# Attention and mixture-of-experts block: the attention stage's units written out instead of looped

### What is the reference?

```python
xn = _layernorm(x, axis=-1)
s = _L0_attn_ref(xn, L0_attn_Wq, L0_attn_Wk, L0_attn_Wv, L0_attn_Wo, L0_attn_rel_emb)
g = _silu(_L0_ffn_ref(xn, L0_ffn_router_weight, L0_ffn_gate_up_proj, L0_ffn_down_proj))
x = x + s * g

# _L0_attn_ref
q = q * cos + _rotate_half(q) * sin
k = k * cos + _rotate_half(k) * sin
bias = rel_emb[buckets].transpose(2, 0, 1)[None]
scores = jnp.einsum('bhqd,bhkd->bhqk', q, k) / sqrt(HD) + bias
scores = jnp.where(causal, scores, jnp.float32(-1000000000.0))
attn = jax.nn.softmax(scores, axis=-1)
ctx = jnp.einsum('bhqk,bhkd->bhqd', attn, v)
return ctx @ Wo

# _L0_ffn_ref, for each expert
gate, up = jnp.split(h @ gu.T, 2, axis=-1)
out = jax.nn.silu(gate) * up @ dp.T
return (acc + w[:, None] * out, None)
```

### What does the change do?

Every engine's program of stage c is written out for all units, START (-3) to 31, with constants in place of the loop registers. The helper that ran a loop is left as a plain Python loop, the table of plans has an entry for every unit, and GpSimd's own loop goes as well. Nothing else is changed.

```diff
-        plans = {u: plan(u) for u in [*range(START, 1), 1, NU - 3, NU - 2, NU - 1]}
+        plans = {u: plan(u) for u in range(START, NU)}
...
-        def run(eng, body):
-
-            for u in range(START, NG):
+        def run(body):
+
+            for u in range(START, NU):
                 body(u, u // NG, u % NG)
-            with eng.Fori(1, B - 1) as i:
-                for j in range(NG):
-                    body(i * NG + j, i, j)
-            for j in range(NG):
-                body(NU - NG + j, B - 1, j)
...
-            run(sp, body)
+            run(body)
...
-            run(pe, body)
+            run(body)
...
-            run(v, body)
+            run(body)
...
-            run(act, body)
+            run(body)
...
             pool.wait_ge(yrow_ready, 4)
-            body(0)
-            body(1)
-            with pool.Fori(2, NU - 3) as u:
-                body(u)
-            for u in range(NU - 3, NU):
+            for u in range(NU):
                 body(u)
             norm(NU - 1)
```

### What does the profiler show before the change?

The page is one execution under the profiler, slowest core; times in us unless marked ns, Lnnn a source line. Parts: engine busy times, 40 slices in busy tenths (PEclk is TensorE's granted clock), DMA queues, the critical chain, the costliest instruction groups (busy, mean ns, idle before and its releaser), DMA issues. The chain is left out here.

```text
span 2111.7 us, 41982 instructions
## 1 busy us (share of the span) xinstructions
PE 1761.2 (83%) x10133; PEld 941.6 (45%) x10134; DVE 1513.8 (72%) x4710; ACT 1056.6 (50%) x2307; POOL 952.2 (45%) x1018
## 2 busy tenths in 40 slices
PE   4352699999996898998898899899889889988767
PEld 3351366666664343444444344444344444442255
DVE  5565233333436899898899889889899888989445
ACT  1010233333332366766676666576667667666522
POOL 2776211111115356556456556546545655553200
PEclk8555799999997799999999999999999999999889
DMA  5775333322223443443363353344345344433099
GB/s 180 253 275 195 130 112 105 107 91 86 88 82 53 55 83 69 72 83 65 62 100 55 69 96 57 68 88 70 62 82 81 52 89 73 64 64 59 26 321 326
DMA packets 178699, 219.04 MB, mean 104 GB/s; under 512 B 60567, under 2 KB 136602, under 8 KB 176460
## 3 DMA queue, kind: packets, MB, share of 16 engines
q1 hardware_dynamic: 159308, 164.84, 36.1%
q0 software_dynamic: 19200, 51.93, 7.0%
HBM read 95.70 MB, written 76.69 MB: 82 GB/s over the span
## 5 line engine op out<-in xcount | busy, mean ns | idle before, releaser
L1274 ACT ACTIVATE c_prob<-c_ps 128x512 f32<-128x512 f32 (+2 forms) x1248 | 646.2, 568 | 250.9 <-DVE c_ps L1213 226.3
L1076 PE MATMUL c_ps<-c_qst,c_kst 99*128 99x512 bf16 (+3 forms) x1536 | 437.7, 337 | 38.2 <-ACT c_prob L1274 25.1
L1213 DVE TENSOR_TENSOR c_ps<-c_ps,att_bias 128x240 f32<-128x240 f32 (+2 forms) x896 | 379.7, 437 | 109.9 <-PE c_ps L1076 100.9
L1057 PE MATMUL c_ps<-c_kst,c_qst 96*128 96x512 bf16 (+3 forms) x1536 | 419.6, 341 | 35.8 <-issue 18.8
L1183 DVE CUSTOM_DVE_ANT_1 c_ps<-c_ps,att_biasT 128x512 f32<-128x512 f32 x600 | 408.0, 707 | 17.0 <-PE c_ps L1057 14.3
L1087 PE MATMUL c_ps<-c_prob,c_vst 128*32 128x512 f32 (+3 forms) x3072 | 330.0, 502 | 44.4 <-ACT c_prob L1274 42.6
L1076 PEld LDWEIGHTS c_ps<-c_qst,c_kst 99*128 99x128 bf16 x1536 | 135.4, 98 | 393.9 <-ACT c_prob L1274 197.6
L589 PE MATMUL b_ps<-ffn_wgu,b_xT 128*128 x544 | 258.4, 598 | 0.8 <-ACT b_xT L637 0.4
L673 DVE SCALAR_TENSOR_TENSOR b_ga<-b_th,b_ps 128x256 f32<-128x256 f32 x136 | 57.2, 421 | 275.5 <-ACT b_th L644 275.5
L562 POOL DMA_DIRECT2D tiles_y<-b_y x136 | 73.5, 540 | 349.4 <-DVE b_y L686 349.0
L1057 PEld LDWEIGHTS c_ps<-c_kst,c_qst 96*128 96x128 bf16 x1536 | 140.0, 99 | 173.1 <-DVE c_mp L1183 51.8
(11 more groups left out here) (142 smaller groups left out, 2223.5 us busy)
## 6 DMA issues: line engine op xcount, KB each, us to landing
c_qst<-c_part SPq DMA_DIRECT2D x192, 128.0 KB, 4.6
c_kst<-c_part SPq DMA_DIRECT2D x192, 128.0 KB, 5.8
b_xt<-queue_x SPq DMA_DIRECT2D x136, 128.0 KB, 2.1
tiles_y<-b_y POOLq DMA_DIRECT2D x136, 128.0 KB, 2.2
a_xb<-in_x SPq DMA_DIRECT2D x8, 1024.0 KB, 6.3
xT<-a_xT SPq DMA_DIRECT2D x8, 1024.0 KB, 12.0
att_xT<-xT SPq DMA_DIRECT2D x8, 1024.0 KB, 5.8
gate<-c_z SPq DMA_DIRECT2D x32, 256.0 KB
```

Of the source, the lines that this page charges most:

```text
L1057: ins = M.matmul(bank[:, c:c + keys], qst[0:KROWS, j % NG, h, qt * P:(qt + 1) * P], kst[0:KROWS, j % NG, h, k0:k0 + keys], start=True, sto ...
L1076: ins = M.matmul(st_ps[q % NS][:, at:at + e - c], kst[0:KROWS + MROWS, j, h, kt * P:(kt + 1) * P], qst[0:KROWS + MROWS, j, h, kt * P + c:k ...
L1213: V.tensor_tensor(near, near, bias[:, j * G + h:j * G + h + per, 0:w], ALU.add).then_inc(biased, 1)
L1274: nc.scalar.activation(prob[:, at:at + per, c:e], st_ps[q % NS][:, 0:per * (e - c)].rearrange("p (h k) -> p h k", h=per), ACT.Exp).then_in ...
```

### What were the times without the change?

| what | value |
|---|---|
| median of 3 runs | 2109.18 us (2105.81 to 2114.02) |
| the profiled execution's own time | 2113.51 us |
| its span in the profile | 2111.7 us |
| TensorE (PE) busy | 1761.2 us, 83% |
| VectorE (DVE) busy | 1513.8 us, 72% |
| ScalarE (ACT) busy | 1056.6 us, 50% |
| GpSimd (POOL) busy | 952.2 us, 45% |
| mean granted TensorE clock | 0.921 of full speed |
| instructions on record | 41982 |

### What was predicted before the run?

TensorE and VectorE, both busy about 90% in the attention stage, bound each other, so pauses delay the end. Five turns of 4.6 us plus 1.5 us for the exit, 24 us, and a small part of 6 us gave 2084 us, range 2073 to 2099.

### Faster or slower?

Change in run time: -1.1%.

| | before | written out |
|---|---|---|
| median | 2111.39 us (2105.81 to 2114.02) | 2088.17 us (2085.52 to 2090.67) |
| ratio, 95% interval | | 0.9892 (0.9871 to 0.9914) |
| span of the profiled execution | 2111.7 us | 2089.0 us |

The account below looks back on a forecast made before the run.

Parts of the forecast that it names:

- The sum: Looped stretch of the attention stage: five turns at 4.6 us plus 1.5 us for the exit, 24 us saved.
- The exit: Unit in which the loop ends: takes 40.95 us instead of 39.39, counted as 1.5 us saved.
- The engine: Where the loop turns: TensorE stands 3.32 us for its own instructions, and VectorE then waits 3.45 us for it.
- The register arithmetic: In the waits of the looped units: worth nothing, since units inside and before the loop both take 39.4 us.
- The slow units ahead of a turn: Four units just ahead of a turn or exit, 40.9 us at clock 0.96: 6 us more if loop-caused, small part counted.
- The strongest way to the other side: Written-out instructions arriving late dip the clock: all 24 units at 41.0 us, 984 instead of 979 us, kernel 2114 us.

### Why was the prediction right in the sum and wrong in the engine?

**The cause.** The gain is the five turns of the loop. At each jump back TensorE, VectorE and ScalarE each stand for some 2 to 3.5 us with nothing to wait for but their own instructions (3.0 to 3.5 us on TensorE with its loop alone put back, 2.8 to 3.1 us on VectorE and 2.2 to 2.8 us on ScalarE in the traces where theirs are seen), and TensorE's clock falls after it. The pauses lie side by side: with all loops but TensorE's put back VectorE stood 2.95 us until 1197.74 us and ScalarE 2.76 us until 1197.97, and a turn cost no more than with one engine's loop (units of 43.5 to 43.7 us). With all engines looped, a unit with a turn took 43.9 to 44.1 us, and 39.32 us is what a unit takes undisturbed. Written out, the 24 units that held the turns and the exit took 955.8 instead of 979.4 us, and the kernel 2088.17 instead of 2111.39. The dose agrees: with eight units to a pass, two turns instead of five, the kernel took 2100.91 us beside 2113.71, so 4.3 us for each turn that went.

**The sum: right, a part of it by luck.** It was 5 turns of 4.6 us and 1.5 us for the exit, 24.5 us, written down as 24; 23.2 us came. Reading what a turn costs by the distance between two marks of the same kind, with a turn and without, held the pause, what the other engines made good, and the slow clock in one number. In the profiled pair the five units with a turn gave 19.4 us and not 23, since three of them still lie in slow clock, without a pause (40.1 to 40.9 us); the exit gave 1.6 and the other units of the stretch 2.6.

**The exit: no cost of the loop.** The prediction counted 1.5 us for leaving the loop, since the unit of the exit took 40.95 us. In the trace of before TensorE and VectorE never stand over 0.8 us in the first 10 us of that unit; only the clock falls, to 0.51 over 4 us (columns: busy us of TensorE, its weight loads, VectorE, ScalarE and GpSimd, then clock, DMA share and GB/s):

```profile
1854.51:1858.51 4.00, 3.52 (x14) 2.40 (x14) 3.47 (x18) 1.14 (x2) 1.01 (x1) 0.51 0.32 101
```

With eight units to a pass the loops of TensorE, VectorE and ScalarE still end in this unit, and it took 39.32 us at a clock of 1.00; with TensorE's loop alone put back, 39.32 us as well. So this term was a fall of the clock that came in the one execution and not in the other, and that it agreed is luck.

**The engine: wrong.** The prediction said that TensorE stands and VectorE waits for it. With TensorE written out and the others looped the kernel still took 2108.76 us; with TensorE's loop alone 2109.72 us; with VectorE's alone 2108.5 us, all about 0.2% below the looped kernel. Each of the two engines pauses by itself, and each is enough for nearly the whole cost. Taking TensorE's jump away by itself brought only 5.0 us of 23 (2108.76 beside 2113.71): the others' were waiting beneath. VectorE's jump alone taken away was not tried, but TensorE's alone leaves 2109.72 us. The row "VectorE waited 3.45 us for TensorE" was true and misleading: VectorE had gone idle at 1035.69 us, so a pause of its own of 2.8 to 3.1 us would have ended by 1038.8 us (an estimate from the traces where it is seen), just ahead of 1039.14, when TensorE's result came, and only what ends last is named. ScalarE's loop alone cost less, 2097.4 us beside 2088.17 written out: ScalarE is busy 70% of a unit and has slack behind its pause, while TensorE and VectorE are busy 90%. GpSimd's loop was free (2085.81 us with its 26 turns); SyncE's alone was not tried.

**Why a turn pauses.** The queues that bring instructions show it. In the looped kernel three turns less, at nearly the same count of instructions, took 6 packets of 16 KB from one queue (79 for 85) and 10 of 8 KB from the other (96 for 106). With one engine's loop alone put back, a packet comes in each of the five pauses, on the first queue for TensorE and on the other for VectorE and ScalarE; in the same stretch of these five units written out, the first queue brought one and the other none. One pause of each, TensorE (1194.82 to 1197.85 us), VectorE (1029.67 to 1032.58) and ScalarE (1031.76 to 1033.99):

```profile
q8 instruction: 1, 0.02, 2.0%
...
q14 instruction: 1, 0.01, 1.1%
...
q14 instruction: 1, 0.01, 1.0%
```

The looped GpSimd, whose pass is short, has no pause and fewer packets, 68 for 74 on the other queue. The Trainium skill, page "Runtime: NRT & Kernel Launch", section "Instruction fetch mechanics", says that an engine fetches its instructions ahead only in sequence, and that a taken branch to a page it doesn't hold makes it stop for the fetch; the traces agree, with 3.0 to 3.5 us on TensorE. The same section of the Trainium skill calls the crossing of a block in straight code mostly hidden; here too the trace agrees, as undisturbed written-out units take 39.31 to 39.32 us throughout, with no pause of that kind.

**The register arithmetic: nearly right.** The prediction took it as worth nothing, as units in the loop and ahead of it both took 39.4 us. The units ahead of it took 39.31 and 39.32 us in the same trace. An undisturbed unit took 39.39 us in the loop and 39.32 written out, 0.07 us or 1.7 us over 24 units. It goes with TensorE: 39.39 us with TensorE's loop alone, 39.32 with all loops but TensorE's.

**The slow units ahead of a turn: not shown to be the loop's.** The prediction counted a small part of 6 us for four units of 40.9 us at a clock of 0.96, each just ahead of a turn or the exit, in case the loop caused them. Written out, the same stretch has six units of 40.8 to 41.1 us, five of them in other places, and the first units of the stage, whose code is the same in both, lost 4.8 us to such units (42.02, 40.85 and 40.81 us for 40.30, 39.32 and 39.31). With eight units to a pass the units ahead of the turns and the exit took 39.39, 39.38 and 39.40 us. So such units come in both kernels and move. The strongest way to the other side, all 24 units at 41.0 us, did not come: in the written-out stretch TensorE, VectorE and ScalarE never stand over 0.8 us for their own instructions.

### What carries over to other kernels?

Where engines run a loop together, their jump-back pauses lie side by side: the cost is counted once for each turn, and it goes only when every engine without slack is written out, or has fewer turns. The price of a turn is read from two equal marks: how much longer the distance between them is with a turn than without. Here it was 4.3 to 4.7 us, about 3% of a pass of 160 us. A pass short enough not to be fetched again, as GpSimd's here with 24 arithmetic instructions, turns for nothing and can stay a loop. A term read from one unit, as the exit's here, may be the clock's: the unit of the exit took 40.95 us in one looped kernel and 39.32 in another.

### What did the runs show of the hardware?

The clock of TensorE falls in steady work too, and equal work does not settle whether it does. Two units of the kernel after, in windows of 4 us from the same place in the unit; the columns are the busy us of TensorE, of its weight loads, of VectorE, ScalarE and GpSimd, then the granted clock, the DMA share and GB/s:

```profile
1511.91:1515.91 4.00, 2.84 (x18) 1.60 (x17) 4.00 (x22) 2.06 (x4) 3.09 (x4) 1.00 0.43 133
1515.91:1519.91 4.00, 3.53 (x11) 1.02 (x11) 3.71 (x13) 3.66 (x8) 1.83 (x2) 0.84 0.53 134
1519.91:1523.91 4.00, 4.00 (x22) 1.69 (x21) 2.77 (x8) 2.61 (x6) 1.16 (x1) 0.73 0.01 1
1352.75:1356.75 4.00, 2.84 (x18) 1.60 (x17) 4.00 (x22) 2.06 (x4) 3.09 (x4) 1.00 0.43 133
1356.75:1360.75 4.00, 3.53 (x16) 1.21 (x15) 4.00 (x15) 3.81 (x8) 1.83 (x2) 1.00 0.54 130
1360.75:1364.75 4.00, 3.44 (x27) 1.35 (x29) 3.64 (x13) 2.98 (x8) 1.15 (x1) 1.00 0.03 8
```

Ahead of the fall TensorE had been busy 2.84 of 4 us in both. In the first unit part of the next 8 us ran at half the clock, 1.2 GHz of 2.4, and the unit took 40.86 us; in the second the clock held and it took 39.32. So this fall cost 1.5 us; in two other units with a mean clock of 0.96 the cost was 0.6 and 0.8 us (39.93 and 40.12 us). The two units differ in what came before: the unit ahead of the first ran at a clock of 0.96, the one ahead of the second at 1.00. What decides between them stays open; no run tried it.
